# The place of the second norm's statistics in VectorE's order, in a fused cross-attention and feed-forward kernel

## The edit

VectorE's step lists its stages in another order. The low part of the probabilities (`p_rest`, tile k) moves from ahead of the second norm's statistics (`stat2` and `moments2`, tile k - 4) to behind them. `stat2` and `moments2` then follow `residual` and `moments1`. The written-out order of the first three and of the last tiles is not changed.

```diff
             step = staged((-7, stat1), (7, result), (0, maximum), (0, shift), (2, reciprocals), (-2, take_q),
-                          (2, take_o), (3, o_rest), (4, residual), (-2, next_keys), (-7, moments1), (0, p_rest), (4, stat2),
-                          (4, moments2))
+                          (2, take_o), (3, o_rest), (4, residual), (-2, next_keys), (-7, moments1), (4, stat2), (4, moments2),
+                          (0, p_rest))
```

## The program it belongs to

```python
# x: 8 x 1024 x 512, ctx: 8 x 64 x 512, 16 heads of 32
def attention(query, ctx):
    q, k, v = query @ Wq.T + bq, ctx @ Wk.T + bk, ctx @ Wv.T + bv    # split into heads
    probs = softmax(einsum('bqhd,bkhd->bhqk', q, k) / sqrt(32))
    return einsum('bhqk,bkhd->bqhd', probs, v) @ Wo.T + bo

def ffn(x):
    y_freq = einsum('bnd,do->bno', fft(x), w_real + 1j * w_imag)
    return real(ifft(y_freq)) + bias

x = x + attention(layernorm(x), ctx)
x = x + ffn(layernorm(x))
```

## The kernel as it stood

| what | us |
|---|---|
| median of 3 runs | 704.07 (702.93 to 708.02) |
| profiled execution, its own time | 703.93 |
| its span in the profile | 702.1 |
| TensorE busy | 663.1 (94%) |
| VectorE busy | 621.3 (88%) |
| GpSimd busy | 570.0 (81%) |
| ScalarE busy | 409.1 (58%) |

### Profiler output for the unedited kernel

How to read it: one execution, slowest core, us unless ns; L and a number is a source line. 1 busy time by engine, 2 the same in 40 slices (tenths; PEclk the granted TensorE clock), 3 DMA queues, 4 the chain that set the end, 5 groups by cost and what they waited for, 6 DMA issues and landing times.

```text
span 702.1 us, 19583 instructions
## 1 busy us (share of the span) xinstructions
PE 663.1 (94%) x7820; PEld 436.9 (62%) x7820; DVE 621.3 (88%) x926; ACT 409.1 (58%) x560; POOL 570.0 (81%) x660
## 2 busy tenths in 40 slices
PE   7796898899999999999999999999999999999986
PEld 3565776466656666666666566666666666666542
DVE  3976799998999899999999999899998999888964
ACT  2546457655665566666666665566666566754531
POOL 4396547998888988998989888989899898986643
PEclk9998999999999999999999999999999999999999
DMA  8973178899999999999999999999989999988884
GB/s 262 335 171 76 31 125 149 139 199 207 187 196 196 190 187 197 204 183 170 205 184 208 197 189 192 199 197 196 195 166 190 188 205 196 175 161 164 162 154 134
DMA packets 349502, 127.45 MB, mean 182 GB/s; under 512 B 337634, under 2 KB 337762, under 8 KB 349156
## 3 DMA queue, kind: packets, MB, share of 16 engines
q1 hardware_dynamic: 349412, 126.21, 94.7%
HBM read 25.51 MB, written 16.78 MB: 60 GB/s over the span
## 4 chain that ended last, share of the span: by engine, by line
PE 31%; POOL 18%; DMA 16%; DVE 16%; SPq 8%; issue 6%; ACT 4%; DVEq 0%; ACTq 0%; POOLq 0%
PE ps_ffn L1239 9%; PE ps_q L1202 9%; PE ps_proj L1228 7%; DMA rows<-in_x_dram 6%; POOL n_parts L445 6%; DMA n2T<-n_parts 4%; DMA oT<-o_parts 4%; SPq L371 3%; DVE most L911 3%; PE ps_s L1189 2%; PE ps_o L1216 2%; DVE o_parts L784 2%; POOL rows L511 2%; SPq L329 2%; DMA mirror<-in_w_halves_dram 2%
## 5 line engine op out<-in xcount | busy, mean ns | idle before, releaser
L1202 PE MATMUL ps_q<-n1T,WqT 128*128 128x128 f16 x3072 | 185.9, 221 | 3.2 <-DMA n1T<-n_parts 2.8
L445 POOL TENSOR_TENSOR n_parts<-n,n_parts 128x512 f16<-128x512 f32 x125 | 159.1, 1273 | 29.1 <-ACT n_parts L583 29.0
L1202 PEld LDWEIGHTS ps_q<-n1T,WqT 128*128 128x128 f16 x3072 | 175.0, 99 | 10.8 <-DMA n1T<-n_parts 3.0
L685 ACT ACTIVATE prob<-shifted,factors 128x1024 f32<-128x1024 f32 x64 | 73.5, 1148 | 179.8 <-DVE shifted L917 179.8
L1239 PE MATMUL ps_ffn<-ffn,n2T 128*128 128x512 f16 x732 | 168.1, 379 | 8.9 <-DMA n2T<-n_parts 8.9
L1228 PE MATMUL ps_proj<-WoT,oT 128*128 128x512 f16 x744 | 170.8, 379 | 5.1 <-DMA oT<-o_parts 4.9
L1239 PEld LDWEIGHTS ps_ffn<-ffn,n2T 128*128 128x128 f16 x732 | 70.4, 98 | 98.8 <-DMA n2T<-n_parts 15.0
L1228 PEld LDWEIGHTS ps_proj<-WoT,oT 128*128 128x128 f16 x744 | 68.4, 98 | 79.7 <-DMA oT<-o_parts 6.3
L511 POOL TENSOR_TENSOR rows<-rows,bias_rows 128x512 f32<-128x512 f32 x64 | 103.9, 1625 | 0.0
L445 POOL TENSOR_TENSOR qT<-q_sum,qT 128x512 f16<-128x512 f32 x64 | 79.2, 1237 | 20.2 <-ACT qT L583 18.4
L947 DVE SCALAR_TENSOR_TENSOR prob_parts<-prob,prob_parts 128x1024 f16<-128x1024 f32 x64 | 92.2, 1440 | 3.3 <-ACT prob_parts L691 3.2
(11 more groups left out here) (115 smaller groups left out, 790.7 us busy)
## 6 DMA issues: line engine op xcount, KB each, us to landing
rows<-in_x_dram SPq DMA_DIRECT2D x32, 512.0 KB, 5.1
out_dram<-rows SPq DMA_DIRECT2D x31, 512.0 KB, 5.6
ctx_raw<-in_ctx_dram SPq DMA_DIRECT2D x4, 256.0 KB, 6.0
wk_raw<-in_Wk_dram SPq DMA_DIRECT2D x4, 256.0 KB, 6.4
ffn<-in_Wq_dram SPq DMA_DIRECT2D x1, 1024.0 KB, 8.5
n1T<-n_parts SPq DMA_TRANSPOSE x64, 3.8
wv_raw<-in_Wv_dram SPq DMA_DIRECT2D x1, 1024.0 KB, 5.7
wo_raw<-in_Wo_dram SPq DMA_DIRECT2D x1, 1024.0 KB, 8.3
```

The source lines that it names most:

```text
L445: return pool.tensor_tensor(to, whole, high, ALU.subtract)
L685: act.activation(prob[:], shifted[:].rearrange("p h n -> p (h n)"), ACT.Exp, scale=factors[:, SCORES:SCORES + 1]).then_inc(p_made, 1)
L1202: last = pe.matmul(ps_q[:, P * j:P * j + P], WqT[:, left, c, P * j:P * j + P], n1T[:, t % 2, right, c], start=(c == 0 and i == 0), stop=(c ...
```

## On the chip

The edit cost 0.74% of the run time.

| | median us | lowest to highest | runs | span of the profiled run |
|---|---|---|---|---|
| before | 705.14 | 702.93 to 708.02 | 6 | 702.1 |
| changed | 711.11 | 707.97 to 711.96 | 6 | 706.1 |

The ratio is 1.0074, with a 95% interval of 1.0054 to 1.0095: the change costs 5.2 us (0.0074 x 705.1; the medians are 6.0 apart). The two profiled runs, of 703.93 and 707.97 us, are 4.0 us apart, so the traces can account for 4.0 us. One run, of the old order with the low part of the probabilities replaced (further down), took 968.03 us at a granted clock of 0.655 and is left out of all times.

A forecast was written before the change was run, and what follows sets the result against it. It took TensorE to bound the kernel in the steady part. Its terms were 0 from the order and minus 1 to plus 2 us from contention, giving a forecast of 704 us, range 700.5 to 709.

The forecast's parts named there:

- TensorE bounds the kernel: In the steady part TensorE is busy 98.23 of 100 us, and one tile takes about 9.5 us.
- the transpose of the probabilities has slack: The low part ends at 353.92, its transpose is issued at 357.82; 0.9 us later still leaves about 3 us.
- the earlier statistics gain nothing: Second norm's statistics move about 0.9 us earlier, but GpSimd's own order holds it until 358.79, so earlier moments wait.
- VectorE's sum stays as it is: On VectorE the change removes and adds no instruction, so its total work was claimed unchanged.
- the last term of its sum: VectorE's low part against GpSimd's operations: minus 1 to plus 2 us from contention, most of it in slack.
- at most the 4.0 us of waits can be won: TensorE's waits for the transposed second norm, 4.0 us in 7 waits over 500 us, cap any gain.
- The strongest way to the other side: Shifted low part holds GpSimd's second-norm work 0.5 us in each of about 30 tile pairs, transpose without slack: about 715 us.

## Looking back

### Why the prediction was wrong, and what costs the 5 us

The main cause of the measured 1.0074: VectorE's low part of the probabilities and GpSimd's elementwise operations exclude each other, and the place 0.9 us later is a worse one. It now meets the low parts of the second norm and of the query. Such a pair took 2.15 and 2.14 us instead of 1.19 and 1.16, the query's low part went from 1196 to 1421 ns on average, and VectorE's busy time rose by 13.6 us without one more instruction. Most of that rise is one step further on: the low part of the attention output (0.68 us where it meets nothing), which meets GpSimd's bias addition in the same way, went from 1070 to 1246 ns. What shows it: with an equally long VectorE operation that does not exclude GpSimd in that place, the old order took 695.2 us and the new one 696.8 us; and a variant of the new order (the first norm's aggregation earlier) that took 719.8 us fell to 695.7 us with that one operation replaced.

Point by point:

- That TensorE bounds the kernel was right: a step with nothing late takes 9.47 us in both kernels, and nearly all even steps do.
- That the transpose of the probabilities has slack was right: SyncE never waited for that low part in the steady part of either kernel. That the earlier statistics gain nothing fits the traces, in which GpSimd reaches the second norm's moments by its own order in both kernels; no run tests it by itself.
- That "VectorE's sum stays as it is" was wrong: 621.3 us became 634.9, all of it waiting inside instructions. This did not cost by its size: 0.2 us of harmless work a tile added to the kernel before left it at 704.2 us against 706.0.
- The step that failed is the last term of its sum, "minus 1 to plus 2 us from contention": it measured plus 5.2 us. The mechanism was named, but sized from one pair of instructions in one step, and with most of it put down to slack. The slack was over-rated because TensorE's waits were read without those of its weight loads: 4.0 us in 7 waits, where the weight loads waited 8.7 us, and all but 0.1 us of what the steps lost fell in every second one. In those steps the second norm's transpose was issued 2.51 us behind the scores on average and landed 4.04 us later (3.06 to 5.43), when the product is due at 6.78: 0.2 us of slack on average, and none wherever the landing was slow. After the change it was 2.62 and 4.12 us, and no slack was left on average. Two paths were left out: the transposed attention output, through which the odd steps lost 2.5 us of 8.0 before and 3.9 of 12.0 after, and SyncE's order, in which the second norm's transpose stood ready behind another in 13 odd steps instead of 8.
- That at most the 4.0 us of waits can be won was wrong too: with the first norm's aggregation earlier, the old order gained 5.3 us (706.0 to 700.7), and with the low part of the probabilities replaced by a maximum, some 9.
- The strongest way to the other side, the shifted low part holding GpSimd's second-norm work on a chain without slack, was the right mechanism, though only one of the ways to TensorE. It supposed 0.5 us in each of about 30 pairs of tiles; that is 15 us, which from 704 gives 719 us and not the 715 that it states. The odd steps lost 0.16 us more on average, in a few large pieces (five steps late by more than 1 us, one before).
- The range ended at 709 us. Its base was also low: the kernel before took 704.07 us in the three runs then known and 705.14 in six.

What stays open is the exact way from the exclusion to the few late steps. The trace shows GpSimd later at its bias addition, VectorE later behind it, and on the other side a shorter deviation chain; the kernel before with those 0.2 us a tile added has VectorE as late at the moments of the first norm in even steps (8.35 us behind the scores, as in the changed kernel, against 7.92 before) and loses nothing. With the first norm's statistics over 352 of 512 columns, the changed order has longer meetings (1530 and 1478 ns for the low parts of the probabilities and of the query, against 1469 and 1421) in a profiled run of about the same time (708.2 and 708.0 us), and its median is back at 705.5 us. So no single one of these times gives the loss. That it comes from how the two engines' phases meet is the likely reading and not shown; shown is only that the exclusion of the low part of the probabilities is the condition for it.

### What to carry to other kernels

An order of work on VectorE is also an order against GpSimd: before moving an operation with two SBUF inputs, look at what GpSimd does at its new time, and at several steps of the pipeline, not at one. A single stretched instruction in a timeline (1.07 us for two elements) is the sign of an exclusion between engines; the groups' mean durations, compared with the shortest one of the kind, tell how long the engines spend in it. But a longer stretch is not by itself a longer kernel: the time moves only where the stretch makes something late that TensorE waits for. And slack is read in the stage that is late, here every second step, with the waits of TensorE's weight loads counted.

### What the runs showed that was not expected

- An operation that waits for the other engine shows as a longer instruction, not as idle time, on both engines: 1.16 to 2.14 us on GpSimd, 1.19 to 2.15 us on VectorE. Busy time then is not work: GpSimd's was 570.0 us before and 515.4 us in the changed order with the replacement, for the same GpSimd instructions.
- Adding 0.2 us of VectorE work a tile made the kernel 0.34% faster (0.9966, 0.9949 to 0.9983). No run separates why; that the two engines then meet at other moments is the likely reason.
- A transpose's time from issue to landing differs from step to step: the one of the attention output took 5.8 us on average in every second step and 3.4 us in the others. Loads and stores are issued in every second step too; no run separates whether they are the cause.
- The same small move, an aggregation of 0.17 us placed 2 to 3 us earlier, made one order 0.8% faster and the other about 1.1% slower than it was (1.0181 against 1.0074, each to the kernel before).
